# Normalising chunks 6 to 15 of the attention input on VectorE instead of ScalarE

## What was changed

`norm` on ScalarE and the two GpSimd operations that make `nmr` go. VectorE runs the existing `norm_a` for chunks 6 to 15 too, four operations of 128 x 512 per step, right behind the second block of values (`v_of(j, 1)`) and ahead of `q_recip(b, 2)`. On ScalarE the normalisation stood between `exp_k(j, 0)` and `exp_q(q, 0)`. The data stays the same but for rounding.

```diff
@@ scalar
-            def norm(j):
-                if not is_chunk(j):
-                    return
-                act.wait_ge(nmr_ok, 2 * (j - XT0 + 1))
-                for t in range(TT):
-                    nc.scalar.activation(xa[:, t, :], xa[:, t, :], ACT.Identity, scale=rsa[:, t:t + 1],
-                                         bias=nmr[:, t:t + 1]).then_inc(xn_ok, 1)
@@ scalar, main loop
                 exp_k(j, 0)
-                norm(j + 1)
                 exp_q(q, 0)
@@ gpsimd, rstd_a
-                if j < XT0:
-                    return
-                nc.gpsimd.tensor_scalar(nmr[:, :], mva[:, :, 0], -1.0, None, ALU.mult).then_inc(nmr_ok, 1)
-                pool.wait_ge(rsa_ok, 2 * j + 2)
-                pool.wait_ge(nmr_ok, 2 * (j - XT0) + 1)
-                nc.gpsimd.tensor_tensor(nmr[:, :], nmr[:, :], rsa[:, :], ALU.mult).then_inc(nmr_ok, 1)
@@ vector, main loop
                 q_scale(b, 2)
                 v_of(j, 1)
+                norm_a(j + 1)
                 q_recip(b, 2)
                 q_grid(b, 2)
                 q_adaln(b, 3)
```

More of the change, by code:

```diff
@@ L109, in adaln_block @@
         rsa = sb("rsa", [P, TT])
-        nmr = sb("nmr", [P, TT])
         mhalf = sb("mhalf", [P, TT])
@@ L174, in adaln_block @@
             sem, ("sta_ok", "rsa_ok", "xn_ok", "t_done", "hhi_ok", "hlo_ok", "k_mm", "v_mm", "ke_ok", "k_ok", "v_ok", "kvs"))
-        xn_st, tt_ok, nmr_ok = map(sem, ("xn_st", "tt_ok", "nmr_ok"))
+        xn_st, tt_ok = map(sem, ("xn_st", "tt_ok"))
         xt_ld = [sem(f"xt_ld{i}") for i in range(2)]
```

## The program it belongs to

```python
h = _layernorm(x, axis=-1) * (1 + ca) + sa
x = x + ga * _L0_attn_ref(h, ...)      # linear attention, 512 features
h = _layernorm(x, axis=-1) * (1 + cb) + sb
x = x + gb * _L0_ffn_ref(h, ...)       # rows quantised to a 6-bit grid in blocks of 32, one 512 x 512 product
# attention
Q, K = elu(h @ Wq + bq) + 1, elu(h @ Wk + bk) + 1;  value = h @ Wv + bv
KV, Ksum = sum over s of K * value, sum over s of K
out = gelu((Q * KV / (Q * Ksum + 1e-06)) @ Wo + bo)
```

## The kernel as it stood

| what | value |
|---|---|
| median of three runs (lowest, highest) | 987.18 us (986.03, 987.44) |
| the profiled execution's own time | 988.7 us |
| its span in the profile | 986.9 us |
| TensorE matmuls busy | 958.7 us, 97% |
| VectorE busy | 814.5 us, 83% |
| ScalarE busy | 659.0 us, 67% |
| GpSimd busy | 417.5 us, 42% |
| L888, the normalisation on ScalarE, 40 tiles | 29.2 us, 802 ns each |

### Profiler output for the unedited kernel

The page is one execution under the profiler, slowest core; times in us unless marked ns, Lnnn a source line. Parts: engine busy times, 40 slices in busy tenths (PEclk is TensorE's granted clock), DMA queues, the critical chain, the costliest instruction groups (busy, mean ns, idle before and its releaser), DMA issues.

```text
span 986.9 us, 13548 instructions
## 1 busy us (share of the span) xinstructions
PE 958.7 (97%) x4348; PEld 775.4 (79%) x4348; DVE 814.5 (83%) x1605; ACT 659.0 (67%) x1090; POOL 417.5 (42%) x378
## 2 busy tenths in 40 slices
PE   6989998999999999999999999999999998999998
PEld 2758786788888888888888888888888787787787
DVE  5799769897878789887878879887888868899886
ACT  3444557766958577685857578685756766977961
POOL 0080322462808255270816446081634542642342
PEclk9999999999999999999999999999999999999999
DMA  8647657755554646584473555576445134274212
GB/s 304 261 171 258 231 217 209 281 139 152 186 186 171 166 154 199 172 290 140 176 196 131 159 206 180 160 272 188 140 123 197 50 118 131 71 250 139 54 54 86
DMA packets 146520, 171.89 MB, mean 174 GB/s; under 512 B 97784, under 2 KB 97784, under 8 KB 136720
## 3 DMA queue, kind: packets, MB, share of 16 engines
q1 hardware_dynamic: 146448, 171.01, 52.7%
HBM read 102.78 MB, written 68.20 MB: 173 GB/s over the span
## 4 chain that ended last, share of the span: by engine, by line
PE 76%; DVE 8%; ACT 7%; DMA 3%; issue 3%; POOL 1%; SPq 1%; DVEq 0%; ACTq 0%; POOLq 0%
PE kvq_ps L465 42%; PE o_ps L465 25%; PE ta_ps L465 3%; PE tx_ps L570 2%; DMA ffn_columns<-wd_lo 2%; PE o_ps L603 1%; ACT xr L913 1%; DVE hu_lo L1643 1%; ACT xr L916 1%; DMA wof<-wmod 1%; DVE hu_lo L1576 1%; PE ta_ps L481 1%; DVE xa L1558 1%; DVE xr L1635 1%; DVE xr L1618 1%
## 5 line engine op out<-in xcount | busy, mean ns | idle before, releaser
L465 PE MATMUL kvq_ps<-hu_hi,w_hi 128*128 128x512 f32 x512 | 202.9, 396 | 5.4 <-DVE ek L1595 2.8
L465 PE MATMUL kvq_ps<-hu_lo,w_hi 128*128 128x512 f32 x512 | 199.7, 390 | 0.0
L465 PE MATMUL kvq_ps<-hu_hi,w_lo 128*128 128x512 f32 x512 | 199.4, 389 | 0.0
L1352 POOL TENSOR_TENSOR g<-g,rows 128x512 f32<-128x512 f32 x44 | 57.4, 1316 | 265.3 <-ACT g L967 265.3
L465 PEld LDWEIGHTS kvq_ps<-hu_hi,w_hi 128*128 128x128 f32 x512 | 96.1, 188 | 26.6 <-DVE ek L1595 4.1
L465 PEld LDWEIGHTS kvq_ps<-hu_lo,w_hi 128*128 128x128 f32 x512 | 96.1, 188 | 20.5
L465 PEld LDWEIGHTS kvq_ps<-hu_hi,w_lo 128*128 128x128 f32 x512 | 96.3, 188 | 19.1
L465 PE MATMUL kvq_ps<-hq_hi,w_hi 128*128 128x512 f32 x256 | 101.4, 396 | 1.3 <-DVE xr L1618 1.1
L1367 POOL TENSOR_TENSOR h<-y,s 128x512 f32<-128x512 fp8e4 x56 | 72.7, 1298 | 68.3 <-DVE y L1732 68.3
L465 PE MATMUL kvq_ps<-hq_lo,w_hi 128*128 128x512 f32 x256 | 99.9, 390 | 0.0
L465 PE MATMUL kvq_ps<-hq_hi,w_lo 128*128 128x512 f32 x256 | 99.7, 389 | 0.0
(11 more groups left out here) (282 smaller groups left out, 2351.5 us busy)
## 6 DMA issues: line engine op xcount, KB each, us to landing
xa<-x SPq DMA_DIRECT2D x16, 1024.0 KB, 5.7
h_spill<-hu_hi SPq DMA_DIRECT2D x16, 1024.0 KB, 5.2
h_spill<-hu_lo SPq DMA_DIRECT2D x16, 1024.0 KB, 7.5
hq_hi<-h_spill SPq DMA_DIRECT2D x16, 1024.0 KB, 6.1
hq_lo<-h_spill SPq DMA_DIRECT2D x16, 1024.0 KB, 8.2
misc<-x SPq DMA_DIRECT2D x64, 256.0 KB, 2.9
out<-g SPq DMA_DIRECT2D x48, 256.0 KB, 2.3
xn_tokens<-xa SPq DMA_DIRECT2D x11, 1024.0 KB, 5.3
```

Of the source, the lines that this page charges most:

```text
L465: last = pe.matmul(psum, a, b, start=start and m == 0, stop=stop and m == len(parts) - 1)
L1352: nc.gpsimd.tensor_tensor(gt(b)[:, t, :], gt(b)[:, t, :], rows[:, GA, :], ALU.mult).then_inc(gg_ok, 1)
```

## Timing with the edit

Run time stayed within half a per cent, up by 0.32%.

The median is 991.08 us (989.77 to 991.65, seven runs) against 987.44 us for the kernel before (986.03 to 988.54, seven runs beside them): a ratio of 1.0032 with a 95% interval of 1.0021 to 1.0044. The change costs 3.6 us. The profiled execution's span went from 986.9 to 989.6 us.

The account below looks back on a forecast made before the run. TensorE was taken to bound the main loop (559.97 of 560.00 us busy). An added 2.3 us against 2.1 us of slack stalls each of ten steps 0.2 to 0.3 us, 2 to 3 us in all: 989.8 us, range 986.8 to 995.0.

Parts of the forecast that it names:

- That freeing ScalarE wins nothing: Main loop: TensorE sets the pace, and the time freed on ScalarE (422.50 to 425.42) was a gap anyway.
- A slack of 2.1 us ahead of the third tile's transposes: GpSimd's rescaling ends at 437.95, TensorE transposes that tile at 440.05: about 2.1 us of slack.
- 2.3 us of added time on VectorE: Four operations of about 0.53 to 0.54 us, some stretched by GpSimd; estimated 1.8 to 2.6 us per step.
- The upper bound of the same sum: Ten steps cost up to 6 us if the added VectorE operations take 2.6 us per step.
- That the third query block would be covered, since TensorE is later too: Third query block on VectorE: about 2.2 us of slack, covered because TensorE is later after the third tile's stall.
- That the later store and reload of the chunk lands in time: Store and reload of the normalised chunk move some 8 us later; data lands just as the transposes want it.
- The way to the other side, operations of 1.8 us and no stall: Operations take 1.8 us, both slacks hold, TensorE never waits, about 987.2 us; chance of the same time 0.38.

## Afterwards

### Why the prediction was right

The forecast was 989.8 us, slower by a stall of 0.2 to 0.3 us in each of the ten steps of the main loop. The kernel took 991.08 us, 3.6 us more than before. The main cause was the one named: **TensorE, which sets the pace, waits in each step for the third tile's transposes, because four new VectorE operations stand ahead of that tile's quantisation.** With the change kept and TensorE's transposes of that tile moved 2.7 us later, the kernel took 987.86 us, a ratio of 1.0002 (0.9993 to 1.0011) to the kernel before; with the change undone and four operations of the same size, whose results nothing reads, put at that place, it took 991.08 us, as much as with the change.

A plain step (j = 6; the loop runs from j = 5 to 14) shows it. Timelines of the kernel before: for the third tile VectorE's reciprocal, GpSimd's rescaling, TensorE's weight loads and matmuls for the transposes; then the third of the step's four query blocks on VectorE, which frees a bank, and the weight load that needs this bank.

```profile
264.41 0.24 DVE L1725 RECIPROCAL r<-s 128x16 f32<-128x16 f32 x1
...
265.46 1.50 POOL L1367 TENSOR_TENSOR h<-y,s 128x512 f32<-128x512 fp8e4 x1 [0.66 <-DVE y L1732]
...
268.46 0.59 PEld L570 LDWEIGHTS tx_ps<-ident,h 128*128 128x128 f32 x4
...
268.69 0.60 PE L570 MATMUL tx_ps<-ident,h 128*128 128x128 f32 x4
...
279.59 0.75 DVE L1618 SCALAR_TENSOR_TENSOR xr<-kvq_ps,b_all,xr 128x512 f32<-128x512 f32 x1 [1.72 <-ACT xr L918]
...
280.39 0.19 PEld L465 LDWEIGHTS kvq_ps<-hq_hi,w_hi 128*128 128x128 f32 x1
```

And the kernel after, with the four new operations first:

```profile
264.94 2.04 DVE L1542 TENSOR_SCALAR xa<-xa,mva,rsa 128x512 f32<-128x512 f32 x4
...
266.90 0.24 DVE L1709 RECIPROCAL r<-s 128x16 f32<-128x16 f32 x1
...
267.94 1.49 POOL L1351 TENSOR_TENSOR h<-y,s 128x512 f32<-128x512 fp8e4 x1 [2.62 <-DVE y L1716]
...
269.48 0.42 PEld L569 LDWEIGHTS tx_ps<-ident,h 128*128 128x128 f32 x4 [0.50 <-POOL h L1351]
...
269.49 0.66 PE L569 MATMUL tx_ps<-ident,h 128*128 128x128 f32 x4
...
280.44 0.75 DVE L1602 SCALAR_TENSOR_TENSOR xr<-kvq_ps,b_all,xr 128x512 f32<-128x512 f32 x1
...
281.24 0.19 PEld L464 LDWEIGHTS kvq_ps<-hq_hi,w_hi 128*128 128x128 f32 x1
```

Before, GpSimd ends at 266.96 and the weight load starts at 268.46: 1.50 us of slack. After, 1.96 us were added, GpSimd ends at 269.43, and the weight load stands still for 0.50 us. Some 0.2 us of this is made good: before, the first weight load ran 0.23 us ahead of its matmul (268.46 and 268.69), after, 0.01 us (269.48 and 269.49). What the step loses is read off a load of ScalarE's function table that comes once, at its end; here the loads at the ends of steps j = 5 and 6, before and after:

```profile
233.68 1.28 ACT L1151 ACT_TABLE_LOAD   x1
...
290.05 1.28 ACT L1151 ACT_TABLE_LOAD   x1
```

```profile
234.23 1.28 ACT L1141 ACT_TABLE_LOAD   x1
...
290.89 1.28 ACT L1141 ACT_TABLE_LOAD   x1
```

56.37 us became 56.66. Over the ten steps such lines give a loss of 2.54 us: 0.29 to 0.37 in seven of them, 0.01 to 0.14 in three (j = 8, 9 and 13). The timed difference, 3.6 us with an interval of 2.1 to 4.3, agrees.

Point by point:

- *That freeing ScalarE wins nothing: right.* Its 2.92 us of normalisation per step filled a gap. In the kernel after, the next exponential still starts when TensorE's query product is done, after 2.92 us of idle time.
- *A slack of 2.1 us ahead of the third tile's transposes: too large.* It was 1.50 us in a plain step. Two things were misread, both in the step that was read, j = 9. The chain shows the piece of transposes from 440.05, where the matmuls' piece before it ends in that view; the first weight load, which is what needs the tile, starts at 439.66, which leaves 1.71 us behind GpSimd's end at 437.95. And that step is no plain one: TensorE comes later in it, and it lost only 0.14 us.

```profile
439.66 0.58 PEld L570 LDWEIGHTS tx_ps<-ident,h 128*128 128x128 f32 x4
```

- *2.3 us of added time on VectorE: also too large.* It was 1.96 us. The two errors, 0.60 and 0.34 us, cancel in part: the forecast took 2.3 - 2.1 as 0.2 to 0.3 us, while 1.96 - 1.50 is 0.46, of which 0.29 stays. That the forecast comes so near is in part luck; the mechanism is not. (The upper bound of the same sum was added up wrongly: operations of 2.6 us give ten times 0.5, so 5 us and not 6.)
- *That the third query block would be covered, since TensorE is later too: right.* The slack there was VectorE's 1.72 us of idle time ahead of it in a plain step, less than the 2.2 us of the forecast; 1.96 us of new work would make it 0.24 us late. In the change TensorE is late itself by then, and no weight load waits. With the transposes moved later, TensorE does wait there, 0.23 us at the weight load in this step, but the step is only 0.07 us longer than before the change.

```profile
279.76 0.19 PEld L464 LDWEIGHTS kvq_ps<-hq_hi,w_hi 128*128 128x128 f32 x1 [0.23 <-DVE xr L1602]
```

- *That the later store and reload of the chunk lands in time: right.* In the kernel after VectorE never waits for the reloaded chunk in the loop, and four spare operations with store and reload unmoved gave the same 991.08 us. It does not have much room: with the normalisation two operations further down, VectorE waited for the reload in three steps, 2.6 us in all.
- *The way to the other side, operations of 1.8 us and no stall:* 1.8 us would still have been more than the 1.50 us of slack; it needed 1.50 us or a little more.

The Trainium skill, on the page "Perfetto Trace Analysis", section "Optimizing Scalar/DVE Operations", says that an operation which either engine can do is faster on VectorE where a performance mode applies, and that moving work to ScalarE may make sense where VectorE is saturated. The trace agrees that VectorE is faster, 1.96 us for what took 2.92 us on ScalarE; whether a performance mode applied, no run shows. It goes further on the second point: VectorE was busy for 83% of the span, not saturated, and the place of the work in its queue still cost 3.6 us.

### What to carry to other kernels

Where one engine is busy for all of a loop, ask of work that moves between the others only what stands behind it in the new queue, and how long before the busy engine needs it; beyond that slack each microsecond costs nearly a whole one (here 1.78 us of a step for 1.83 us more on VectorE), below it next to nothing. The length of the work is that at its new place: the same four operations took 2.04 us at one place and 3.62 us at another. Read the slack to the weight load, not to the matmul or a merged piece of the chain, and in a plain step. If there is none, the order of the busy engine can be the cheaper thing to alter: putting one later product ahead of the transposes took the loss away.

### What was not expected of the hardware

The same four VectorE operations (128x512, f32, SBUF to SBUF, subtract and multiply by per-partition scalars) took 2.04 us where GpSimd was busy for 0.38 us of the stretch, and 3.62 us two operations further down, where it was busy for 2.72 us. In one plain step of that run GpSimd's two operations last from 267.10 to 268.38 and from 268.35 to 269.82 us. VectorE's four, one by one (ns, start us):

```profile
L1542 DVE TENSOR_SCALAR xa<-xa,mva,rsa x1: 540/540/540, 266.9 to 266.9; 128x512 f32<-128x512 f32 x1
L1542 DVE TENSOR_SCALAR xa<-xa,mva,rsa x1: 1272/1272/1272, 267.4 to 267.4; 128x512 f32<-128x512 f32 x1
L1542 DVE TENSOR_SCALAR xa<-xa,mva,rsa x1: 1516/1516/1516, 268.6 to 268.6; 128x512 f32<-128x512 f32 x1
L1542 DVE TENSOR_SCALAR xa<-xa,mva,rsa x1: 535/535/535, 270.0 to 270.0; 128x512 f32<-128x512 f32 x1
```

The first started 0.16 us ahead of GpSimd and the last behind its end; both took 0.54 us. The two that started while a GpSimd operation ran took 1.27 and 1.52 us, and each ended some 0.28 us behind that operation's end. GpSimd itself did not become slower: its two took 2.75 us together, and 2.78 us in the change as made. No run without GpSimd's operations was made.

Moving the normalisation there, past the tile that TensorE waits for, so made the kernel 1.6% slower (1004.23 us) and not as fast as before; VectorE's waits for the reloaded chunk, 2.6 us in three steps, have a share in that.

The Trainium skill's page "SBUF — State Buffer", section "Who interferes with whom", says that a VectorE operation of this kind in a two-port mode and a GpSimd operation share one pair of ports, which the first holds to its end while the other is blocked. The trace agrees on the order: only the operations that started second were long, and they ended behind GpSimd's. Whether they stood wholly still until then can't be told, since 0.28 us is less than the 0.54 us that one takes alone, and since the profile's spans of GpSimd are rough.
